# Root-of-sum gates, mixed second-layer units and four-head output products in a six-block transformer kernel

## The diff under test

- Gates of F0: 9 VectorE steps in place of 17. The two best logits are taken by `max` and marked by `match_replace`; the exponential is taken of half the difference to the best, so it is the root of the weight; the gate is that times (sum of squares)^-0.5. At the start ScalarE takes the exponential before, not after, the split of piece 2, and one weight piece fewer is split ahead of the first item.
- TensorE makes 14 + 4 + 6 + 8 products of a constant tile in the first item, read by nothing.
- F1: units 0 to 6 and 16 (15 of the 33 chunks) make their down product of split numbers: ScalarE makes the high part of h, VectorE (GpSimd in unit 6) the low part. Units 7 to 15 (WHOLE) stay as before. All of F1's weight is split on chip, 11 pieces in place of 6; the plain float32 weight of the units in WHOLE is then loaded over their split one.
- A1: output products for four heads at a time, with 8 buffers of transposed probabilities in place of 4.

```diff
+HR = 4
+POOL_LO = (6, 7, 9, 10)
+WHOLE = (7, 8, 9, 10, 11, 12, 13, 14, 15)
...
+    if kind == "F1" and c in WHOLE:
+        return dict(act="act", h="dve")
     if kind == "F1":
-        return dict(act="act", h="dve")
+        return dict(act="act", h="dve", hi="act", lo="pool" if c in POOL_LO else "dve")
...
+PT_BUFS = {"A0": 4, "A1": 8}
+PV_HEADS = {"A0": 2, "A1": 4}
...
-    ("F0", "F0"): {11: (1, 2), 12: (3, 4, 5, 6, 7, 8, 9, 10), 13: (11, 12, 13, 14), 14: (15, 16, 17)},
+    ("F0", "F0"): {11: (1, 2), 12: (3, 4, 5), 13: (6, 7, 8), 14: (9,)},
...
-    ("A0", "F0"): {17: (1, 2), 18: (3, 4, 5), 19: (6, 7, 8, 9, 10), 20: (11, 12, 13, 14), 21: (15, 16, 17)},
+    ("A0", "F0"): {17: (1, 2), 18: (3, 4, 5), 19: (6, 7, 8), 20: (9,)},
...
-        P0 = add_pieces(w0_in, flat(w0hi), flat(w0lo), UP0, lambda n: (0, 0, -1 if n < STAGES else 3 * n - 10))
+        P0 = add_pieces(w0_in, flat(w0hi), flat(w0lo), UP0, lambda n: (0, 0, -1 if n < 3 else max(1, 3 * n - 10)))
...
-        P1 = add_pieces(w1_in, flat(w1hi), flat(w1lo), even(NC1 * P),
-                        lambda n: (2, (3 + 5 * n) // NU0, (3 + 5 * n) % NU0))
+        P1 = add_pieces(w1_in, flat(w1hi), flat(w1lo), even(NC1 * 256),
+                        lambda n: (2, (3 + 5 * n // 2) // NU0, (3 + 5 * n // 2) % NU0))
...
-            sp.wait_ge(y_done.sem, y_done.at(2, 0, 0))
-            sp.dma_start(flat(w1d), w1d_in).then_inc(dma_w1d, 16)
...
+            sp.wait_ge(w_lo, P1[1])
+            for c in WHOLE:
+                sp.dma_start(w1d[:, 2 * c - 1:2 * c + 1, P:2 * P],
+                             w1_in.rearrange("p (c k) -> p c k", k=256)[:, 2 * c - 1:2 * c + 1, P:2 * P]).then_inc(dma_w1d, 16)
...
-                nc.gpsimd.tensor_tensor(g_sq[:].rearrange("p t k -> p (t k)"), g_w[:].rearrange("p t k -> p (t k)"),
-                                        phalf[:], ALU.pow).then_inc(gate_sqrt.sem, 1)
+                nc.gpsimd.tensor_tensor(g_s[:, 1, :], g_s[:, 0, :], nhalf[:], ALU.pow).then_inc(gate_sqrt.sem, 1)
...
-                    nc.scalar.activation(g_x[:], g_e[:], ACT.Exp).then_inc(gate_exp.sem, 1)
+                    nc.scalar.activation(g_x[:], g_e[:], ACT.Exp, scale=0.5).then_inc(gate_exp.sem, 1)
...
+            def hi_of(ph, it, c):
+                g, n = slot(ph, it, c), width(ph, c)
+                act.wait_ge(*h_made.at(g))
...
+                nc.scalar.activation(hhi[:, g % RING, 0:n], h_f[:, g % HR, 0:n], ACT.Copy).then_inc(hi_made.by(g), 1)
...
+                    if c >= 1 and c - 1 not in WHOLE:
+                        hi_of(ph, it, c - 1)
...
             xt_hi_of(0, 0, MISC)
-            pieces_hi(0, 0, -1)
+            piece_hi(0)
             gate_act_of(0, 0)
+            piece_hi(2)
...
+            def lo_of(ph, it, c):
+                g, n = slot(ph, it, c), width(ph, c)
+                dve.wait_ge(*hi_made.at(g))
+                nc.vector.tensor_tensor(hlo[:, g % RING, 0:n], h_f[:, g % HR, 0:n], hhi[:, g % RING, 0:n].bitcast(F32),
+                                        ALU.subtract).then_inc(lo_made.by(g), 1)
...
+            def keep_warm(n):
+                for _ in range(n):
+                    nc.tensor.matmul(bank[7][:, 0:N], warm[:, 0:P], warm[:], start=True, stop=True)
...
-                    mm = nc.tensor.matmul(acc_of(it), wd[:, ch, :], h0[:, s % RING, cols], start=start, stop=stop)
+                    if kind == "F0":
+                        mm = nc.tensor.matmul(acc_of(it), w0d[:, ch, :], h0[:, s % RING, cols], start=start, stop=stop)
+                    elif c in WHOLE:
+                        mm = nc.tensor.matmul(acc_of(it), w1d[:, ch, P:2 * P], h0[:, s % RING, cols], start=start, stop=stop)
+                    else:
+                        mm = three(acc_of(it), w1hi[:, ch, 128:256], w1lo[:, ch, 128:256], hhi[:, s % RING, cols],
+                                   hlo[:, s % RING, cols], start=start, stop=stop)
...
+                        keep_warm(6)
                         turn_xe(ph, it, 0)
+                        keep_warm(8)
...
-            def pv_of_two(ph, a, it, u):
+            def pv_of(ph, a, it, u):
...
-                pe.wait_ge(*pt_made(ph, it, u))
-                pe.wait_ge(*pt_made(ph, it, u + 1))
+                heads, bufs = range(u, u + PV_HEADS[a.kind]), PT_BUFS[a.kind]
+                for h in heads:
+                    pe.wait_ge(*pt_made(ph, it, h))
...
-                    for h in (u, u + 1):
+                    for h in heads:
...
+            pe.wait_ge(warm_made, 1)
+            keep_warm(14)
             pe.wait_ge(dma_ident, 16)
             turn_xn(0, 0, MISC)
+            keep_warm(4)
             pe.wait_ge(router_split, 4)
             route(0, 0)
```

More of the change, by code:

```diff
@@ L257, in chunks_of, with build @@
     return [2 * c - 1, 2 * c] if c else [0]
-def build(nc, x_in, w0_in, w0d_in, router_in, wqkv_in, wout_in, w1_in, w1d_in, bias1_in, const_in, sel_in,
+def build(nc, x_in, w0_in, w0d_in, router_in, wqkv_in, wout_in, w1_in, bias1_in, const_in, sel_in,
           wa1_in, bqk1_in, wo1_in, brow1_in, rows_dram, out):
@@ L292, in build @@
         r = region_b()
-        w1hi = place("w1hi", [P, NC1, P], F32R, r)
-        w1lo = place("w1lo", [P, NC1, P], F32R, r)
-        w1d = place("w1d", [P, NC1, D], F32, r)
+        w1hi = place("w1hi", [P, NC1, 256], F32R, r)
+        w1lo = place("w1lo", [P, NC1, 256], F32R, r)
+        w1d = place("w1d", [P, NC1, 256], F32, region_b())
         x = place("x", [P, TILES, D], F32)
@@ L315, in build @@
         rstd = place("rstd", [P, BT], F32)
-        phalf = place("phalf", [P, 2 * BT], F32)
+        g_top = place("g_top", [P, BT, 8], F32)
+        warm = place("warm", [P, N], BF16)
         nhalf = place("nhalf", [P, BT], F32)
@@ L333, in build @@
         g_mx = place("g_mx", [P, BT, 8], F32, shared)
[L334 to L339, removed]
+        g_rep = place("g_rep", [P, BT, E0], F32, shared)
+        g_s = place("g_s", [P, 2, BT], F32, shared)
+        g_q = place("g_q", [P, BT, E0], F32, shared)
+        g_m = place("g_m", [P, BT, E0], F32, shared)
         e_m, e_w, e_cw, e_r1, e_r2, e_mixed = e_rep, e_sig, e_b, e_a, e_sig, e_rep
@@ L354, in build @@
         spreads = [place(f"spread{i}", [P, 2 * N], F32, r) for i in range(4)]
+        hhi = place("hhi", [P, RING, 2 * N], F32R, region_d())
         xe = place("xe", [P, 2, 2, BT, D], F32, region_e())
+        h_f = place("h_f", [P, HR, 2 * N], F32)
+        hlo = place("hlo", [P, RING, 2 * N], F32R)
         qk0 = place("qk0", [P, 8, 2, N], F32, region_c())
@@ L384, in build @@
         masked1 = place("masked1", [P, MASKED_BUFS, 320], F32, ra)
-        pt1 = place("pt1", [P, 4, 384], F32, ra)
+        pt1 = place("pt1", [P, PT_BUFS["A1"], 384], F32, region_d())
         spreads += [place(f"spread{i}", [P, 2 * N], F32, ra) for i in range(4, SPREAD_BUFS)]
@@ L422, in build @@
         consts_made = sem("consts_made")
+        warm_made = sem("warm_made")
         router_split = sem("router_split")
@@ L439, in build @@
         logits_read = Signal(sem("logits_read"), F0=1, F1=1)
-        gate_dve = Signal(sem("gate_dve"), F0=17, F1=15)
+        gate_dve = Signal(sem("gate_dve"), F0=9, F1=15)
         gate_exp = Signal(sem("gate_exp"), F0=1)
@@ L453, in build @@
         h_made = Made("h", {"act": sem("h_by_act"), "dve": sem("h_by_dve")})
+        hi_made = Made("hi", {"act": sem("hi_by_act")})
+        lo_made = Made("lo", {"dve": sem("lo_by_dve"), "pool": sem("lo_by_pool")})
         down_done = Signal(sem("down_done"), **UNITS)
@@ L585, in _ @@
             sp.dma_start(sel[:], sel_in[0:96, 0:2048].rearrange("p (c k) -> p c k", c=16)).then_inc(dma_const, 16)
-            for i in range(P0[1], P1[0]):
+            for i in range(P0[1], len(pieces)):
                 piece_in(i)
-            for i in range(P1[0], P1[0] + 3):
-                piece_in(i)
-            sp.wait_ge(y_done.sem, y_done.at(2, 0, 0))
-            sp.dma_start(flat(w1d), w1d_in).then_inc(dma_w1d, 16)
-            for i in range(P1[0] + 3, len(pieces)):
-                piece_in(i)
+            sp.wait_ge(w_lo, P1[1])
+            for c in WHOLE:
+                sp.dma_start(w1d[:, 2 * c - 1:2 * c + 1, P:2 * P],
+                             w1_in.rearrange("p (c k) -> p c k", k=256)[:, 2 * c - 1:2 * c + 1, P:2 * P]).then_inc(dma_w1d, 16)
             def rows_out(ph, it):
@@ L628, in _ @@
         def _(pool):
-            nc.gpsimd.memset(phalf[:], 0.5).then_inc(consts_made, 1)
             nc.gpsimd.memset(nhalf[:], -0.5).then_inc(consts_made, 1)
-            pool.wait_ge(consts_made, 2)
+            pool.wait_ge(consts_made, 1)
             def pieces_hi(ph, it, step):
@@ L653, in sqrt_of @@
             def sqrt_of(ph, it):
[L655 to L657 removed]
+                pool.wait_ge(gate_dve.sem, gate_dve.at(ph, it, 8))
+                nc.gpsimd.tensor_tensor(g_s[:, 1, :], g_s[:, 0, :], nhalf[:], ALU.pow).then_inc(gate_sqrt.sem, 1)
             def gated_x(ph, it, q):
@@ L669, in gated_x, with parts_of_unit @@
```

(98 more changed lines are left out.)

6 lines of the change are left out of this document (2 added, 4 removed).

## The computation

```python
x = x + 0.5 * _L0_ffn_ref(_layernorm(x), ...)     # phase F0: 8 experts of 512, top 2, and a shared MLP
x = x + _L0_attn_ref(_layernorm(x), ...)          # phase A0: 16 heads of 64, window of 64
x = x + 0.5 * _L0_ffn_ref(_layernorm(x), ...)     # phase F0
x = x + 0.5 * _L1_ffn_ref(_layernorm(x), ...)     # phase F1: 64 experts of 64, top 8, and a shared MLP
x = x + _L1_attn_ref(_layernorm(x), ...)          # phase A1: 16 heads of 8, 4 key groups, window of 64
x = x + 0.5 * _L1_ffn_ref(_layernorm(x), ...)     # phase F1

def _L0_ffn_ref(x, ...):
    probs = softmax(flat @ router_w.T)
    topk_p, topk_i = top_k(probs, 2)
    topk_w = topk_p / maximum(topk_p.sum(-1, keepdims=True), 1e-09)
    # combine[t, topk_i] = topk_w
    out = sum_e square(relu(flat @ w_fc[e].T)) @ w_proj[e].T * combine[:, e:e+1]  # and the shared MLP
def _L1_ffn_ref(x, ...):
    # w: sigmoid of the 8 best affinities, divided by their sum; cw[t, idx] = w
    h = silu(einsum('td,edf->etf', xf, W_up))
    y = einsum('etf,efd->etd', h, W_down)
    routed = einsum('etd,te->td', y, cw)              # and the shared MLP
def _L1_attn_ref(x, ...):
    att = softmax(where(mask, -1e9, q k / sqrt(8)))
    out = einsum('bghqk,bgkd->bghqd', att, v)
    return out @ Wo + bo
```

## The kernel as it stood

| what | before |
|---|---|
| time, median of 3 runs | 396.26 us (396.01 to 396.62) |
| profiled execution: its own time / its span | 396.52 us / 394.7 us |
| cores, slowest and fastest span | 394.7 / 390.5 us |
| busy PE, PE weight load, DVE, ACT, POOL | 364.9, 314.1, 198.9, 254.1, 97.7 us |
| chain of waits: PE, DVE, ACT, issue, POOL, DMA | 81%, 6%, 4%, 3%, 3%, 2% |

### Its profile

How to read it: one execution, slowest core, us unless ns; L and a number is a source line. 1 busy time by engine, 2 the same in 40 slices (tenths; PEclk the granted TensorE clock), 3 DMA queues, 4 the chain that set the end, 5 groups by cost and what they waited for, 6 DMA issues and landing times.

```text
span 394.7 us, 7552 instructions; the slowest of 8 cores (390.5 to 394.7 us)
## 1 busy us (share of the span) xinstructions
PE 364.9 (92%) x2520; PEld 314.1 (80%) x2520; DVE 198.9 (50%) x772; ACT 254.1 (64%) x635; POOL 97.7 (25%) x209
## 2 busy tenths in 40 slices
PE   3399999999999987999999999999699989999996
PEld 2299999986776767999899999998476657899995
DVE  4642325027566471452352674644868865565441
ACT  2488888758777456988887364443869865364341
POOL 2630403005444352332200200010647750000000
PEclk9999999999999999999999999999879998999999
DMA  7992013000000004511001832630000000631620
GB/s 149 303 257 85 2 40 81 0 2 1 2 2 1 2 0 139 164 26 55 0 2 21 199 82 72 140 65 0 1 2 3 2 1 8 186 82 41 169 79 13
DMA packets 13641, 24.49 MB, mean 62 GB/s; under 512 B 1985, under 2 KB 5442, under 8 KB 13474
## 3 DMA queue, kind: packets, MB, share of 16 engines
q1 hardware_dynamic: 13602, 24.01, 22.9%
HBM read 23.48 MB, written 0.52 MB: 61 GB/s over the span
## 4 chain that ended last, share of the span: by engine, by line
PE 81%; DVE 6%; ACT 4%; issue 3%; POOL 3%; DMA 2%; SPq 1%; ACTq 0%; DVEq 0%; POOLq 0%
PE bank L1433 30%; PE bank L1320 11%; PE bank L1321 10%; PE bank L1322 10%; PE bank L1657 4%; PE bank L1680 4%; PE bank L1623 3%; PE bank L1646 2%; PE bank L1367 2%; DVE masked L1224 2%; DMA stage<-in_w 2%; PE bank L1648 2%; PE bank L1529 2%; ACT probs L891 2%; PE bank L1682 1%
## 5 line engine op out<-in xcount | busy, mean ns | idle before, releaser
L796 ACT ACTIVATE r_f<-bank 128x512 f32<-128x512 f32 (+1 forms) x140 | 82.1, 588 | 67.9 <-PE bank L1322 66.1
L1433 PE MATMUL bank<-h,w0d 128*128 128x256 f32 x288 | 74.1, 379 | 0.4 <-ACT acc_sb L746 0.4
L1433 PE MATMUL bank<-h,w1d 128*128 128x256 f32 x264 | 67.2, 380 | 0.0
L891 ACT ACTIVATE probs<-masked,negmax 128x128 f32<-128x128 f32 (+1 forms) x128 | 53.5, 421 | 19.4 <-DVE negmax L1224 18.9
L719 POOL TENSOR_SCALAR probs<-probs,rsums 128x128 f32<-128x128 f32 (+1 forms) x128 | 50.7, 410 | 44.7 <-DVE rsums L1238 44.4
L1224 DVE CUSTOM_DVE_ANT_0 masked<-bank,consts 128x128 f32<-128x128 f32 (+1 forms) x128 | 36.0, 318 | 49.6 <-PE bank L1648 48.5
L1433 PEld LDWEIGHTS bank<-h,w0d 128*128 128x128 f32 x288 | 49.1, 189 | 4.7 <-ACT h L804 0.8
L1320 PE MATMUL bank<-xehi,w0hi 128*128 128x256 f32 x128 | 46.5, 364 | 2.9 <-DVE xelo L1147 2.9
L1433 PEld LDWEIGHTS bank<-h,w1d 128*128 128x128 f32 x264 | 45.7, 190 | 4.2
L1320 PE MATMUL bank<-xthi,w1hi 128*128 128x256 f32 x132 | 48.1, 364 | 0.0
L804 ACT ACTIVATE h<-r_f 128x512 f32<-128x512 f32 x72 | 45.4, 632 | 1.8
(11 more groups left out here) (156 smaller groups left out, 702.6 us busy)
## 6 DMA issues: line engine op xcount, KB each, us to landing
spread<-rows SPq DMA_DIRECT2D x40, 256.0 KB, 4.8
stage<-in_w SPq DMA_DIRECT2D x10, 384.0 KB, 6.2
w0d<-in_w0d SPq DMA_DIRECT2D x6, 384.0 KB, 7.6
w1d<-in_w1d SPq DMA_DIRECT2D x1, 2112.0 KB, 9.7
stage<-in_wqkv SPq DMA_DIRECT2D x4, 384.0 KB, 8.6
wout<-in_wout SPq DMA_DIRECT2D x1, 512.0 KB, 7.5
sel<-in_sel SPq DMA_DIRECT2D x1, 384.0 KB, 10.8
stage<-in_wa SPq DMA_DIRECT2D x1, 384.0 KB, 3.6
```

The costliest lines, as they stand in the source:

```text
L796: nc.scalar.activation(r_f[:, g % RR, 0:n], bank[g % UPB][:, 0:n], func).then_inc(act_made.by(g), 1)
L891: ins = nc.scalar.activation(dst, src, ACT.Exp, bias=negmax[:, u % PR, t:t + 1], scale=-1.0, accum_out=sums[:, u % PR, t:t + 1])
L1433: mm = nc.tensor.matmul(acc_of(it), wd[:, ch, :], h0[:, s % RING, cols], start=start, stop=stop)
```

## Expected

The prediction took TensorE to bound the kernel nearly everywhere (busy 92% of the span). Gains of 4.5 us at the start, 4.5 in the second layer's units and 1 in second attention took 396.3 to 386.3 us, between 382.5 and 390.5.

## Measured

New time over old: 1.004, so close to no change.

With the change the kernel takes 398.51 us (median of 20 runs, 393.94 to 399.66) against 396.42 us before; the ratio of the means is 1.004, 95% interval 1.002 to 1.0059. It became a little slower where 386.3 us was forecast.

A forecast was written before the change was run, and what follows sets the result against it.

The forecast's parts named there:

- three terms: Gains counted for the start (4.5 us), the second layer's units (4.5 us) and second attention (1 us).
- the output products of second attention: Second attention: with four heads overlapping as two do, about 0.8 us goes from each of eight groups; 1 us counted.
- I count only 1 us of 6: Second attention: only 1 us of 6 counted, because ScalarE is busy 9.68 us of 10 there and VectorE 9.00.
- the worst case: Second attention: TensorE, with less to do, granted half the clock for long, and late parts delaying down products: 398 us.
- The mixed units of the second layer: Second layer's units: three split products replace 0.43 us by 0.355 us in 15 chunks of four items; 4.5 us counted.
- 0.08 us a chunk: Second layer's down products: saving for each of 15 chunks in four items, 4.7 us, of which 4.5 us was counted.
- Half idle: Second layer's units: ScalarE and VectorE, about half idle, take about 0.6 and 0.7 us more in eight of 17 units.
- The start: First item: 3 us from an earlier exponential and fewer VectorE steps, up to 2 us from warm-up products; 4.5 us counted.
- The extra weight pieces: Third phase: extra weight pieces split on VectorE and GpSimd, which have room; none of it counted.
- The rival that the forecast named: Second attention at half clock for long, and late mixed-unit parts holding up down products: 398 us; chance of slower 0.06.

## Looking back

### Why the prediction was wrong

The forecast was 386.3 us, 10 us less than before; it came to 398.51 us, 2.1 us more by medians (ratio of means 1.004, 1.002 to 1.0059). Of three terms one held and two came out with the other sign.

**The main cause: the output products of second attention (the second layer's attention phase) for four heads at once.** The forecast gave this part a gain of 1 us. With that part alone taken back the kernel took 393.58 us, so it costs 4.9 us; with the second layer's split down products taken out in both, 391.84 against 396.63 us, it costs 4.8. The step that failed is "I count only 1 us of 6": I asked how much of TensorE's saving lay on the path, and gave the clock only a place in the worst case. The saving is real: eight products of four heads take 0.57 us, as four of two heads did, and at one clock (0.92) second attention lasted 55.4 us with four heads and 55.8 to 56.2 with two. But over the eight cores TensorE was granted a mean clock of 0.74 to 0.92 from 270 to 336 us instead of 0.92 to 0.97, with whole stretches at 0.50 (1.2 GHz), and second attention lasted up to 62.1 us instead of 57.2. The time is that of the slowest of eight cores, so the core with the longest slow stretch sets it, and it varied from 393.94 to 399.66 us in 20 runs. On the slowest core TensorE was busy 8.30 us from 300 to 310 us and the clock was 0.50 in the next ten; with two heads it was busy 9.58 us and the clock stayed at 1.00. The Trainium skill, in "TensorE: Matmul & The Clock Gate", Part 1, says of the clock that "the default state is throttled, and activity releases the throttle". The trace agrees in part: behind 7.54 us of 10 (270 to 280 us) the clock was 0.50 with four heads and 0.68 with two, so the busy share of the stretch ahead does not settle it alone.

**Why the clock falls is only half settled.** Two things changed at once: TensorE had less to do, and it waited more, for VectorE's mask ahead of the scores, six or seven times and 5.0 to 5.9 us with four heads, two or three times and 2.3 to 2.6 us with two. With the four-head products made twice, the waits stayed at 5.1 us, the mean clock rose from 0.83 only to 0.89, and the kernel took 397.88 us. With two heads and products of half the columns, the clock fell only to 0.90 and the time to 392.34 us. So less work alone does not do it, and more work does not undo it; that the grouped waits do the rest is argued from those counts and not isolated, since no run changed the waits alone. Nor do the counts say which core falls: in one execution of the change the core at 0.92 waited 5.9 us and the two at 0.74 waited 5.0. Why the cores differ stays open.

**The mixed units of the second layer** (the eight units of an MLP item whose down product is made of split numbers). The forecast counted 4.5 us from 0.08 us a chunk, and held that the added work of ScalarE and VectorE fits because both are about half idle. The first half held: three products take 0.35 us, and the last item gained 1.46 us (31.38 to 29.92 us, from its routing weights to its last accumulator), more than the 1.2 us of the sum. The second half failed. "Half idle" was an average over the item; in units 5 to 7 VectorE also adds the residual, takes the statistics and normalises the next item, and it was busy 5.00 us of 5 from 220 to 225 us. The normalisation stood behind four operations of mixed units, and it took 1.58 us itself, beside the subtraction of a mixed unit on GpSimd, where the same step of the kernel before took 0.59 us (second item of the phase). Its transpose on TensorE waited 1.0 to 1.2 us for it in each of two items of the fourth phase and 1.5 us in the last phase, and the first item of the fourth took 29.5 us instead of 27.6. Net, the mixed units cost 1.7 to 1.9 us. With two heads and the normalisation one unit earlier, ahead of two of the four operations and of GpSimd's subtraction, the wait was gone and the kernel took 389.41 instead of 393.58 us; which of the two did more was not isolated.

**The start.** Forecast 4.5 us, and it came: 4.8 us at the end of the first item, 4.6 us at the end of a kernel with only this part and the weights' new handling (391.84 against 396.40 us). The exponential ran at 8.91 instead of 10.41 us, the gated products from 16.42 instead of 19.53 us, and at 0.28 us each from the first on, where before they took 0.41 us until 23.9 us. No run left out the warm-up products alone, so that they brought the short products forward is argued from these rows. The extra weight pieces, which the forecast put at nothing, cost 0.5 us at most: the change leads by 4.6 us at the first routing exponential of the third phase (140.25 against 144.87 us), where they are split, and by 4.1 us at its end.

**The sum.** Start -4.6, mixed units +1.7, four heads +4.9 make +2.1 us. These are steps from one kernel to the next, so they must add up to the measured difference; that the parts hardly touch each other is shown by the other order, four heads +4.8 and then mixed units +1.9. The rival that the forecast named, half the clock in second attention and late parts of mixed units, came about in its first half; in its second, TensorE waited for the normalisation and not for a part of a down product. It was put at 398 us, with a chance of 0.06 for slower; that this is so near the time measured is partly luck.

### What to carry to other kernels

Where TensorE already waits for other engines, taking work from it and grouping what is left can bring it to half its clock for long (a mean of 0.83 in place of 0.95 here); so price such a saving by the rows at the lower clock, and look at every core, since the slowest sets the time. An engine's share of busy time over a stage says nothing on whether an operation arrives in time: list what stands ahead of the operation that TensorE waits for next, and put that one first. Work for an idle engine is free only where its queue has no such operation behind it, and where it doesn't stretch what runs beside it, as GpSimd's subtraction did to the normalisation.

### What the runs showed of the hardware that was not expected

- Second attention never left TensorE waiting for another engine longer than 1.8 us at a stretch on core 7, yet the clock stood at 0.50 for some 16 us on core 7 (279 to 295 us) and for about 6 us on core 5 (281 to 287 us) in the same execution.
- At the start the record of the granted clock says 1.00 while products take 0.41 us; from 16.6 us, after the warm-up products, the same products take 0.28 us. There the length of a product, not the clock row, shows the level.
- Two normalisations of VectorE took 1.58 us while GpSimd subtracted beside them for 1.27 us, and 0.60 us when they ran a unit earlier, ahead of that subtraction. The Trainium skill, in "SBUF — State Buffer", section "SBUF: two separate sides", says of the port pair that the two engines share that it is "an exclusive lock, not a bandwidth split". The trace agrees as far as it goes, since VectorE's pair ended at 222.76 us, just behind GpSimd's operation (222.68 us).
